# Shared network between the steps of the last groups, routing in two parts, one base projection in the gated unit

### What does this kernel compute?

```python
h = attention_of_patches(x)                      # 12 heads, 64 tokens an image
xn = layernorm(h) * ln_gamma + ln_beta
uv = silu(xn @ uv_W + uv_b)                      # u 384, v 384, base 128 columns
q, k = rope(base * gamma_qk + beta_qk)           # halves of 64 columns swapped
kern = square(relu(q @ k.T / L + bias))
h = h + (u * (kern @ v)) @ o_W + o_b + xn
x = layernorm(h)
top2, idx = top_k(x @ Wr.T, 2)                   # 8 experts
moe = sum(softmax(top2) * (relu(x @ W1[e].T + b1[e]) @ W2[e].T + b2[e]))
shared = relu(x @ sW1.T + sb1) @ sW2.T + sb2     # 768 hidden
out = h + moe + 0.2 * shared
```

### What does the change do?

Both scopes become one. The last group's step and its back part are written anew as one function, in which halves 0 to 5 of the shared network stand between the steps of the gated unit; the other ten halves follow, and the last subtiles stand between the first expert steps. Tokens of the first six groups (24 subtiles) are routed while the last group is worked on, the other 8 subtiles after it. For that each expert has a region of 4096 rows in place of consecutive slots, so that padding is written to 8 x 4096 rows, in eight pieces between the groups. The base of the gated unit is projected once, where a second projection with swapped columns was made; POOL reads the swapped half from the other 64 partitions, in two multiplications of half the partitions. Relu and low parts of the shared hidden layer are made for two chunks at a time. The tail of a split expert weight takes one VectorE operation where it took two.

```diff
-WUV = 2 * E_GAU + 2 * S_GAU
+WUV = 2 * E_GAU + S_GAU
+UV_STEPS = 8
+BATCHES = ((0, NT - 2 * SUB), (NT - 2 * SUB, NT))
+MIXED = 6
 ...
+        def fill_pads(g):
 ...
+            sp.wait_ge(pads_in, 16 * g + 32)
+            sp.dma_start(piece, pads).then_inc(pads_in, 16)
 ...
         with sp.Fori(0, G - 3) as g:
             store_h2(g)
             load_patches(g + 3)
+            fill_pads(g + 1)
             store_x3(g)
 ...
         def rope_second(g):
 ...
-            pool.tensor_tensor(by_image(rope_2), of_base(base[:, 1, :]), table(1), ALU.mult).then_inc(rope_2_half, 1)
-            pool.wait_ge(rope_2_half, g + 1)
+            low, high = slice(0, S_GAU // 2), slice(S_GAU // 2, S_GAU)
+            for n, (to, of) in enumerate(((low, high), (high, low))):
+                pool.tensor_tensor(by_image(rope_2)[to], of_base(base[of, 0, :]), table(1)[of], ALU.mult).then_inc(rope_2_half, 1)
+                pool.wait_ge(rope_2_half, 2 * g + n + 1)
 ...
+        put_gates(0, 0)
+        put_gates(1, 0)
+        send(0, 0, 2)
+        add_b_gau(G - 1)
+        coef2_of(G - 1)
+        send(1, 0, 2)
 ...
+        pool.wait_ge(rows_ready, 2)
+        pool.wait_ge(gates_ready, 2)
+        put_gates(2, 0)
+        send(2, 0, 5)
 ...
+        def last(g):                                  # TensorE
+            b = g - 1
 ...
+            uv(b, 7)
+            turn_att(g, 2)
+            hs(0, (0,))
+            kv(b, 0)
+            pv(g, 3)
+            proj(g, 2)
+            hs(0, (1,))
+            kv(b, 1)
 ...
+            hs(1, (1, 2))
+            uv(g, 0)
+            ys(1, (0,))
+            uv(g, 1)
+            ys(1, (1,))
 ...
+            uv(g, 4)
+            ys(2, (0,))
+            gqk(g)
+            ys(2, (1,))
+            uv(g, 5)
+            hs(3, (0,))
 ...
+            kv(g, 2)
+            hs(4)
+            gau(g, 0, (0, 0))
+            gau(g, 1, (0, 0))
+            ys(4)
 ...
+            for h in range(MIXED, HALVES):
+                hs(h)
+                if h == MIXED:
+                    rank(1)
+                if h < HALVES - 1:
+                    ys(h, range(HS) if h < HALVES - 2 else (0,))
 ...
-        turn_x(0, 0, 0)
-        h(0)
-        turn_x(1, 1, 0)
+        turn_x(0, 0, 0)
+        ys(HALVES - 2, (1,))
+        h(0)
+        turn_x(1, 1, 0)
+        ys(HALVES - 1)
 ...
+            silu(g, 0)                                # VectorE, in its last(g)
+            at = prefix(0)
+            silu(g, 1)
+            place_rows(0, at)
+            gates(0)
+            ys_out(1)
```

More of the change, by code:

```diff
@@ L146, in build_program @@
[L146 to L153, removed]
@@ new lines, in tower @@
+    minus_half, eps, one, minus_one = (kept(n, [P, SUB]) for n in ("minus_half", "eps", "one", "minus_one"))
+    row_max = kept("row_max", [P, 2, 2, PAIRS])
+    inv_sum = kept("inv_sum", [P, 2, PAIRS, 2])
+    stats1 = kept("stats1", [P, SUB, 6])
+    mean_var1 = kept("mean_var1", [P, SUB, 2])
+    coef = kept("coef", [P, 8, SUB])
+    stats2 = kept("stats2", [P, SUB, 6])
+    mean_var2 = kept("mean_var2", [P, SUB, 2])
+    coef2 = kept("coef2", [P, 3, SUB])
+    ones_at = kept.at
+    rope = kept("rope_sb", [P, 3, L])
@@ new lines, in tower @@
+    rope_2 = kept("rope_2", [P, 2, GT])
+    qk_t = kept("qk_t", [P, 2, GT])
+    v_nat = kept("v_nat", [P, SUB, E_GAU])
+    biased = kept("biased", [P, SUB, P])
+    gated = kept("gated", [P, EC, GT])
+    h2 = kept("h2", [P, SUB, EMB])
+    x3 = kept("x3", [P, SUB, EMB])
+    x3_t = gated[:, 0:2]
+    end_at = kept.at
+    ones = Floor(nc, ones_at)("ones", [P, P])
+    after_conv = Floor(nc, conv_at)
+    ws1 = Packed(after_conv, "ws1", HID)
+    xs_t = Packed(after_conv, "xs_t", HT)
+    y_slot_at = after_conv.at
@@ new lines, in tower, with of_expert, hs_bank @@
+    w1_raw = [[after_softmax(f"w1_raw{i}", [P, HID])[:] for i in range(3)], ws1_raw]
+    w1_at = after_softmax.at
+    w1 = after_softmax("w1", [P, NE * 4 * HID], F32R)
+    assert w1_at + 16 * HID <= att_end and w1_at + 3 * 16 * HID <= uv_end and after_softmax.at <= end_at
+    RANKS = 4
+    PARTS = ((0, BT // 2), (BT // 2, BT), (BT, NT))
+    def of_expert(e, i, n=P):
+        return w1[0:n, 4 * HID * e + HID * i:4 * HID * e + HID * (i + 1)]
+    def hs_bank(n):
+        return (2, 3)[n % 2] if n < HP * MIXED else (2, 3, 6, 7)[n % 4]
@@ L226, in front_and_back, with ys_bank, before, first_use @@
+    def ys_bank(m):
+        return (0, 1)[m % 2] if m < HS * MIXED else (0, 1, 5)[m % 3]
+    def before(bank, n):
+        return max((m + 1 for m in range(n) if bank(m) == bank(n)), default=0)
+    def first_use(bank, n):
+        return before(bank, n) == 0
+    def h_pair(b):
+        return psum[:, (2, 3, 6)[b], :]
     weights_in, patch_weights_in, qkv_in = sem("weights_in"), sem("patch_weights_in"), sem("qkv_in")
@@ L277, in front_and_back, with steady @@
     N_CONST = 11
[L279 removed]
+    def steady(eng, first, both):
         first(0)
         with eng.Fori(1, G - 1) as g:
[L284 to L286 removed]
+            both(g)
     def cut(j):
@@ new lines, in _ @@
+        sp.dma_start(ws2_raw[:], d["ws2"]).then_inc(ws2_in, 16)
+        sp.wait_ge(shared_lo, 3)
+        sp.dma_start(b2[:].rearrange("p e n -> p (e n)"), d["b2"].broadcast_to([P, NE * EMB])).then_inc(b2_in, 16)
+        for h in range(HALVES):
+            if h + 1 < HALVES:
+                sp.wait_ge(x_hi, 3 * h + 3)
+                sp.wait_ge(x_lo, 2 * h + 2)
+                load_x3(h + 1)
+            if h == 0:
+                sp.wait_ge(proj_done, SUB * G)
+                load_w1(0)
+                load_w1(1)
+            else:
+                load_h2(h)
+                if h < HALVES - 1:
+                    store(h - 1)
+            if h in W1_LOADS:
+                load_w1(2 + W1_LOADS.index(h))
@@ new lines, in _ @@
+        for (a, b), part in zip(PARTS, sent):
+            for k in range(TOPK):
+                sp.wait_ge(part[k], 16 * (b - a))
+        sp.wait_ge(table_ready, 1)
+        load(0, 0)
+        load(1, 1)
+        store(HALVES - 2)
+        store(HALVES - 1)
+        with sp.Fori(0, (SLOTS - 1) // 2) as i:
+            sp.wait_ge(x_turned, 2 * i + 1)
+            sp.wait_ge(meta_ready, 2 * i + 1)
+            load(2 * i + 2, 0)
+            sp.wait_ge(x_turned, 2 * i + 2)
+            sp.wait_ge(meta_ready, 2 * i + 2)
+            load(2 * i + 3, 1)
@@ new lines, in _, with take_meta @@
+        pool.wait_ge(rows_ready, 2)
+        pool.wait_ge(gates_ready, 2)
+        put_gates(2, 0)
+        send(2, 0, 5)
+        all_sent(0, 1)
+        load_w2(range(0, 2))
+        all_sent(2, 0)
+        put_gates(2, 1)
+        send(2, 1, 6)
+        all_sent(1, 1)
+        load_w2(range(2, 4))
+        all_sent(2, 1)
+        pool.wait_ge(w1_hi, 3 * 6)
+        pool.wait_ge(w1_lo, 2 * 6)
+        load_w2(range(4, NE))
+        def take_meta(s, par, half):
+            pool.wait_ge(x_slot_in[par], 16 * (half + 1))
+            apart(pool, pool_passed)
+            pool.tensor_copy(meta[:, bass.ds(s, 1)].rearrange("p a j w -> p (a j) w"), x_slot[:, par, :, EMB:ROW]).then_inc(meta_ready, 1)
@@ new lines, in add_rows @@
+        def add_rows(s, par, half):
+            take_meta(s + 1, 1 - par, half + par)
+            pool.wait_ge(meta_ready, s + 1)
+            if isinstance(s, int) and s == 0:
+                pool.wait_ge(out_stored, 16 * HALVES)
+            least(pool, added, 32 * s)
+            for j in range(2):
+                apart(pool, pool_passed)
+                pool.tensor_copy(tokens[:, j:j + 1], meta[:, bass.ds(s, 1), j, 1]).then_inc(tokens_ready, 1)
+                pool.wait_ge(tokens_ready, 2 * s + j + 1)
+                pool.wait_ge(y_ready, 2 * s + j + 1)
+                apart(pool, pool_passed)
+                pool.indirect_dma_start(out=d["out"], out_offset=bass.IndirectOffsetOnAxis(ap=tokens[:, j:j + 1], axis=0),
+                                        in_=y_slot[:, j, 1, :], in_offset=None, compute_op=ALU.add).then_inc(added, 16)
@@ new lines, in gate_exp @@
+        def gate_exp(batch):
+            a, b = BATCHES[batch]
+            act.wait_ge(gap_ready, batch + 1)
+            act.activation(gate[:, 2, a:b], gap[:, 0:b - a], ACT.Exp).then_inc(gap_exp, 1)
+        def last(g):
+            b = g - 1
+            residual(b)
+            exp(g, 2)
+            att_t_out(g, 0)
+            tanh_of(b, 4)
+            h1_out(g, 0)
+            shared_weights(0)
+            att_t_out(g, 1)
+            exp(g, 3)
+            tanh_of(b, 5)
+            h1_out(g, 1)
+            shared_weights(1)
+            probs_t_out(g, 2)
+            tanh_of(b, 6)
+            shared_weights(2)
+            probs_t_out(g, 3)
+            one_rows()
+            x_hi_out(0)
+            tanh_of(b, 7)
+            shared_weights_2()
+            att_t_out(g, 2)
+            hs_hi_out(0, (0,))
+            h1_out(g, 2)
+            hs_hi_out(0, (1,))
+            att_t_out(g, 3)
+            h1_out(g, 3)
```

(301 more changed lines are left out.)

1305 lines of the change are left out of this document (564 added, 741 removed).

### What does the profiler show before the change?

The page is one execution under the profiler, slowest core; times in us unless marked ns, Lnnn a source line. Parts: engine busy times, 40 slices in busy tenths (PEclk is TensorE's granted clock), DMA queues, the critical chain, the costliest instruction groups (busy, mean ns, idle before and its releaser), DMA issues. The chain is left out here.

```text
span 1011.0 us, 20038 instructions
## 1 busy us (share of the span) xinstructions
PE 901.5 (89%) x5990; PEld 830.5 (82%) x5991; DVE 593.9 (59%) x1216; ACT 485.1 (48%) x997; POOL 325.4 (32%) x415
## 2 busy tenths in 40 slices
PE   5888999999999999986848899968999999999993
PEld 3667888788788878875747899968999999999993
DVE  3777678686767768674428777743444444444341
ACT  4554363544535463542233455524555555555551
POOL 3012130311213020221210577702444454544453
PEclk9998999999999999998769999978999999999997
DMA  8630030201103030200134477851333333333332
GB/s 282 274 105 1 1 111 0 93 16 39 70 0 109 0 109 0 78 16 17 32 123 144 155 228 232 263 172 25 52 48 56 49 47 51 47 51 55 47 47 23
DMA packets 56648, 82.57 MB, mean 82 GB/s; under 512 B 10411, under 2 KB 45836, under 8 KB 55564
## 3 DMA queue, kind: packets, MB, share of 16 engines
q1 hardware_dynamic: 41164, 63.46, 19.6%
q0 software_dynamic: 15456, 18.75, 10.7%
HBM read 55.58 MB, written 31.41 MB: 86 GB/s over the span
## 5 line engine op out<-in xcount | busy, mean ns | idle before, releaser
L1512 POOL DMA_INDIRECT out<-y_slot,tokens x78 | 126.6, 1623 | 101.8 <-ACT y_slot L1584 68.5
L1687 PE MATMUL psum<-w_sb,h_t 128*128 x936 | 158.4, 327 | 0.0
L1687 PEld LDWEIGHTS psum<-w_sb,h_t 128*128 128x128 f32 x936 | 151.2, 191 | 0.0
L114 PE MATMUL psum<-x_t_hi,ws_hi 128*128 128x256 f32 x330 | 102.4, 310 | 23.4 <-DVE hs_lo L1731 7.8
L114 PE MATMUL psum<-x_t_rest,ws_rest 97*128 97x256 f32 x330 | 95.9, 291 | 0.0
L114 PE MATMUL psum<-x_t_hi,ws_lo 128*128 128x256 f32 x330 | 95.7, 290 | 0.0
L114 PE MATMUL psum<-x_t_lo,ws_hi 128*128 128x256 f32 x330 | 95.6, 290 | 0.0
L114 PE MATMUL psum<-x_t_both,ws_both 128*128 128x256 f32 x330 | 95.5, 289 | 0.0
L114 PEld LDWEIGHTS psum<-x_t_hi,ws_hi 128*128 128x128 f32 x330 | 65.7, 199 | 25.5 <-issue 16.2
L399 POOL TENSOR_TENSOR coef<-coef,minus_half 128x4 f32<-128x4 f32 x8 | 8.2, 1021 | 242.3 <-DVE coef L1077 242.3
L1859 DVE TENSOR_SCALAR h_t<-psum 128x512 f32<-128x512 f32 x39 | 27.0, 692 | 85.2 <-PE psum L114 85.2
(11 more groups left out here) (260 smaller groups left out, 2478.1 us busy)
## 6 DMA issues: line engine op xcount, KB each, us to landing
w_sb<-patches SPq DMA_DIRECT2D x7, 1536.0 KB, 6.9
h_t<-w SPq DMA_DIRECT2D x24, 384.0 KB
slot_rows<-pad_rows SPq DMA_DIRECT2D x1, 7760.0 KB
routing<-slot_rows SPq DMA_DIRECT2D x40, 194.0 KB, 2.7
w_sb<-w POOLq DMA_DIRECT2D x8, 576.0 KB, 6.3
h_of_groups<-h SPq DMA_DIRECT2D x8, 384.0 KB, 2.5
w_sb<-x SPq DMA_DIRECT2D x8, 384.0 KB, 3.0
h_t<-h_of_groups SPq DMA_DIRECT2D x16, 192.0 KB, 3.7
```

Of the source, the lines that this page charges most:

```text
L114: m = pe.matmul(out, stationary[i], moving[i], start=(i == 0), stop=(i == 4))
L1512: pool.indirect_dma_start(out=d["out"], out_offset=bass.IndirectOffsetOnAxis(ap=tokens[:, j:j + 1], axis=0), in_=y_slot[:, j, 1, :], in_of ...
L1687: m = pe.matmul(psum[:, 5 + j, 0:EMB], h_t[:, par, c, P * j:P * j + P], w2[:, bass.ds(e, 1), c, :].rearrange("p a n -> p (a n)"), start=(c ...
```

### What were the times without the change?

| quantity | before |
|---|---|
| time, median of three runs | 1008.84 us |
| span of the profiled execution | 1011.0 us |
| TensorE busy | 901.5 us (89%) |
| VectorE busy | 593.9 us (59%) |
| ScalarE busy | 485.1 us (48%) |
| POOL busy | 325.4 us (32%) |
| moved by DMA | 82.57 MB, mean 82 GB/s |

### What was expected?

The prediction took TensorE to nearly bound the loop, and waits and slow clock to starve it between loop and expert steps. Sum: 1009 - 38 (waits filled) - 6 (projection) = 965 us, range 944 to 990 us.

### Did it help?

Change in run time: +3.5%.

The changed kernel takes 1042.2 us (median of four runs, 1039.38 to 1052.09) where the kernel before took 1008.35 us in the same session: a ratio of 1.0347, 95% interval 1.0293 to 1.0402. It is slower by some 34 us. The profiled execution, the slowest of the four, has a span of 1050.2 us.

A forecast was written before the change was run, and what follows sets the result against it.

The forecast's parts named there:

- of 74 us of idle time and slow clock about half goes, 38 us: Between group loop and expert steps, 438 to 692 us: shared-network halves and early routing fill TensorE's waits, saving 38 us.
- one projection of nine less saves 1.2 us a group, 6 us in the loop: Loop over the groups: one of nine projections goes, about 1.2 us a group, 6 us taken since TensorE nearly bounds it.
- POOL's third pass: Loop over the groups: POOL does three passes of 2.39 us where it did two, within its slack.
- the padding: Queue storing the groups: eight 3,104 KB pieces, all on the path with overlap worth half, give 1075 us; slower: 0.08.
- The expert steps: After the shared network: the expert steps and their tail keep their matmuls and hence their 319 us.

### Why was the prediction wrong?

The forecast was 965 us, with a range of 944 to 990 us; the time was 1042.2 us, where the kernel before took 1008.35 us.

**Main cause: a weight load of 97 partitions runs on one DMA engine.** The changed kernel loads the third part of each expert's first weights as `raw[2][0:97]`, and the kernel before loads 128 partitions. With 97 the queue, once the first two parts had gone, moved mostly 5 to 9 packets of 3,072 B per us, and half of them took 0.12 us or less: about one at a time. The tokens x3 of the shared network's next half, issued behind it, took 13 to 19 us. The packets show why: in the seven x3 loads that stand behind an expert's weights, 180 of the 192 packets started within 2.5 us of the first, and the last 12, one in sixteen, 9 to 16 us after the others; a load is done only with its last packet. In the loads with no weights ahead the last packets came with the rest. With the same code and 128 partitions no load is split in this way, and the time is 983.73 us, 58 us less. With 127 partitions it is 1072.0 us, so neither more bytes nor fewer partitions explain it. The same number put into the kernel before costs it 79 us (1089.24 us). The Trainium skill, "DMA: Bandwidth & Descriptors", section "Why a DMA increments its semaphore by 16 and not by 1", states the rule: a transfer is split over the largest count of engines, up to 16, that divides its slowest dimension on both sides, and it gives 127 partitions as a case of one engine. The traces agree for 97, 127 and 128.

**The step that failed first: of 74 us of idle time and slow clock about half goes, 38 us.** The term was reasoned from the order of TensorE's work alone. The forecast has no term for the loads that the shared network waits for: their cost was left at nothing, as if they were the old ones in another order, and there the 58 us were lost. The mechanism itself was right: from the last group's step to the first output product of the expert steps the kernel before takes 256 us (436.7 to 692.7), the changed one 293 us (439.7 to 733.1), and with two repairs, 128 partitions in the weight load and the fifth projection of the loop back in its place, 223 us (426.6 to 649.6). The 33 us that the order of work is worth with both repairs are near the 38 us forecast.

**The step that failed second: one projection of nine less saves 1.2 us a group, 6 us in the loop.** The matmuls saved are right: the rows that the forecast names give durations, but in the timeline of the kernel before, a projection's five products take 1.26 us from the start of the first to the start of what follows (145.41 to 146.67 us). The price of what they covered was left out. Without the projection TensorE comes from a wait of 0.6 us to transposes, another wait of 0.9 us and 68-column products, and behind that stretch the granted clock was 0.53 for 11 us, almost all at 1.2 GHz in place of 2.4. The loop's period, from POOL's addition of the bias in one group to the next, rose from 57.5 to 58.6 us. Where the fifth projection was put back into that place, with as many projections as in the changed kernel, the clock was 1.00 and the period 56.2 us, 1.3 us less than before, near the 1.2 us forecast. With the weight load repaired this edit took the time from 983.73 to 969.16 us. Eight-column router products in the same place did not hold the clock (1046.06 us). The single projection alone in the kernel before gave 1010.74 us, a ratio of 1.0032 (1.0007 to 1.0056): no faster, where 6 us were forecast.

**What held.** POOL's third pass of 2.38 us, where it made two, cost nothing that shows: with it the period is 56.2 us. Nor did the padding, three times as much, which was named as the strongest way to a slower kernel, at 1075 us: with the whole of it the two repairs give 969.16 us. The kernel did get slower, but not for the reason that was priced for that. The expert steps kept their length: 318 us from the first output product to the end before and 317 us after.

**In sum.** With the two repairs, one number and one moved projection, the change is worth a ratio of 0.961 (0.957 to 0.965) to the kernel before, 39 us, near the 44 us forecast. As it stood, the load of 97 partitions cost 58 us and the hole that the projection left, with its lost clock, 15 us (the second measured with the first repaired).

### What carries over to other kernels?

Before a reordered kernel is priced, read the shape of every transfer that the diff touches: a partition count such as 97 or 127 can cost more than all the work that was moved, and loading the unused partitions too was 58 us faster here. A transfer that is slow on one engine holds back the share that this engine has in the transfers behind it in the queue, and each of them is done only with its last share. So the wait appears on a tile that has nothing to do with it, and when that tile was moved to another queue here, the wait went to the next one. And when dense matmuls are taken out, look at what stands around the hole: put other dense work there, or the clock may take more than the matmuls gave.

### What did the runs show of the hardware that was not expected?

- A slow transfer on one engine doesn't stop its queue; it holds one sixteenth of each transfer behind it. The packets of the 97-partition transfer stayed at 7 to 9 per us even with 58 of the 64 indirect transfers of the scatter left out. With x3 in ScalarE's queue the loads of h2 (rows of the residual) and the stores, still in SyncE's, took 10 to 21 us, while the last packets of x3 came mostly 1 to 2 us, once 6 us, after the others: a transfer in the other queue was held far less.
- Small VectorE copies waited for POOL. While POOL ran its three rotation passes from 506.11 to 513.70 us, three copies of 8, 16 and 32 elements a partition took 2.2 us each and ended with POOL's passes. The copies of 64 and 128 elements right behind took 0.2 us, and so did copies of 8, 16 and 32 elements at 586 us, when POOL ran no such pass. The rows are VectorE's timeline of the changed kernel:

```profile
508.54 0.34 DVE L1896 TENSOR_TENSOR running<-running 128x176 f32<-128x176 f32 x1
508.91 2.23 DVE L1897 COPY running<-running 128x16 f32<-128x16 f32 x1
...
514.10 0.20 DVE L1897 COPY running<-running 128x64 f32<-128x64 f32 x1
```

  The Trainium skill, "SBUF — State Buffer", section "Who interferes with whom", says that a copy can take a port pair that it shares with GpSimd, and that the later of the two then waits for the other's whole instruction. The 2.2 us agree with POOL's 2.4 us passes.
